# The opening of an eight-core Hyena-plus-experts layer: one packed transfer of small vectors, taps handed over transposed, spectra placed between the first turned tiles, weight matrices handed over in chunks

### What is the reference?

```python
# x: (8, 2048, 1024); one sequence per core
def attn(x):                                   # order-2 Hyena, 128 taps per channel
    xn = layernorm(x, gamma, beta)
    v, x1, x2 = split(xn @ W_in + b_in)        # W_in: (1024, 3072)
    y = v.T
    for kern, xi in ((k0, x1.T), (k1, x2.T)):  # kern: (1, 1024, 128)
        y = fft_conv(y, kern, T) * xi
    return x + (y.T @ W_out + b_out)

def ffn(x):                                    # spikes -> 8 experts, top 2 -> decode
    flat = sigmoid(x @ enc_W + enc_b)          # (1024, 2048)
    cont = flat @ s2c_W + s2c_b                # 64 wide
    gates = top2(softmax(tanh(cont @ rW1 + rb1) @ rW2 + rb2))
    out = sum(gates[e] * (relu(cont @ We1[e] + be1[e]) @ We2[e] + be2[e]) for e in range(8))
    return layernorm(sigmoid(sigmoid(out @ c2s_W + c2s_b) @ dec_W + dec_b), ln_g, ln_b)

x = x + layernorm(attn(layernorm(x)))
x = x + layernorm(ffn(layernorm(x)))
```

### What was edited?

The host hands over (1) the constants as one matrix `cC`; (2) twelve small vectors and matrices as one matrix `small`, loaded with one transfer on ScalarE's queue; (3) the taps transposed, in `taps`; (4) the four large matrices with each 512x256 quarter stored as 128 rows of 1024, so that a row of the buffer is one run of 4 KB in place of four of 1 KB. ScalarE issues the loads of `small`, of the cosine and sine matrices and of the taps first of all, then runs one small activation, and normalizes a tile ahead of evicting the tile before. The spectra follow the turned tiles, one half each; ScalarE evicts the cosine part and VectorE the sine part. VectorE takes the statistics of a tile between evictions of earlier ones.

```diff
 SHAPES: W_in, W_out, enc_W, dec_W
+def tiled(w):
+    k, m = w.shape
+    return np.ascontiguousarray(w.reshape(k // 512, 4, 128, m // 256, 256).transpose(0, 3, 2, 1, 4)
+                                ).reshape(k // 512, m // 256, 128, 1024)
 def quarter(kind, g, i, j, sub):
-    w, k = weights(kind)
-    r = i * (k // 2) + sub * 512
-    c = g * 512 + j * 256
-    return w[r:r + 512, c:c + 256].rearrange("(kc p) m -> p kc m", p=128)
+    w, k, c = weights(kind)
+    return w[i * (k // 1024) + sub, c + 2 * g + j]
...
 # TensorE
-        def turn_taps(cj):
...
         def spectra(cj, half):
-            pe.wait_ge(*at("taps_ev", 1, 1))
-            if cj or half:
-                pe.wait_ge(*at("kev", cj - (half == 0), 1 - half, 1))
+            bank = SPECTRA_BANK[cj, half]
+            pe.wait_ge(*at("taps%d" % cj))
...
         for t in range(2):
             turn_xn(0, t, 0)
             turn_xn(0, t, 1)
+            if t == 0:
+                pe.wait_ge(*at("fourier"))
+            spectra(0, t)
...
                             for t in (2, 3):
                                 turn_xn(0, t, 0)
                                 turn_xn(0, t, 1)
-                        if h == 0 and n in (5, 7):
-                            turn_taps((n - 5) // 2)
-                        if h == 0 and n in (9, 11, 13, 15):
-                            spectra((n - 9) // 4, (n - 9) // 2 % 2)
+                                spectra(1, t - 2)
...
 # VectorE
+        dv.wait_ge(*at("x0", 0))
+        stats("ln12", 0, 0, utile(0))
         for t in range(NTQ):
-            dv.wait_ge(*at("x%d" % t, 0))
-            stats("ln12", 0, t, utile(t))
-        dv.wait_ge(*at("gb", 1))
-        for t in range(NTQ):
+            if t + 1 < NTQ:
+                dv.wait_ge(*at("x%d" % (t + 1), 0))
+                stats("ln12", 0, t + 1, utile(t + 1))
             to = blk(s_m, 2 * (t // 2) + 1)
+            dv.wait_ge(*at("small"))
             dv.wait_ge(*at("tp_xn", 0, t, 7))
...
+            spectrum(t // 2, t % 2)
...
 # ScalarE
+        ac.dma_start(s_sml[:, :], dsm[:, :]).then_inc(*dma("small"))
+        ac.dma_start(s_cons[:, 0:256], dcC[:, 0:256]).then_inc(*dma("fourier"))
+        for cj in range(2):
+            ac.dma_start(s_cv[:, 2048 + cj * 1024:][:, 0:1024], dtaps[cj]).then_inc(*dma("taps%d" % cj))
         ac.wait_ge(*at("memset"))
+        ac.activation(s_half[:, 3:4], ZERO, Act.Identity, bias=ZERO)
+        normed("ln12", 0, 0, utile(0), utile(0), 1).then_inc(*up("app", "xn", 0, 0))
         for t in range(NTQ):
-            normed("ln12", 0, t, utile(t), utile(t), 1).then_inc(*up("app", "xn", 0, t))
+            if t + 1 < NTQ:
+                normed("ln12", 0, t + 1, utile(t + 1), utile(t + 1), 1).then_inc(*up("app", "xn", 0, t + 1))
             if t == 0:
-                ac.wait_ge(*at("gb", 1))
+                ac.wait_ge(*at("small"))
             xn_turned(0, t, 0)
+            spectrum(t // 2, t % 2)
...
 # GpSimd
-        for i, (to, name) in enumerate(((s_gA, "L0_attn_gamma"), (s_bA, "L0_attn_beta"))):
-            gp.dma_start(to[:, :], dw[name].rearrange("(kc p) -> p kc", p=128), allow_slow_non_contiguous=True
-                         ).then_inc(*dma("gb", i))
         for t in range(NTQ):
             power("ln12", 0, t)
-        load(s_b2[:, :], dw["L0_attn_b_in"][2048:3072].rearrange("(c p) -> p c", p=128))
-        load(s_encb[:, :], dw["L0_ffn_enc_b"].rearrange("(mc p) -> p mc", p=128))
...
```

More of the change, by code:

```diff
@@ L66, in make_consts @@
     half = np.arange(128) % 64
[L67 to L72, removed]
+    parts = [F[0], F[1], G[0], G[1], np.eye(128), half[:, None] == half[None, :]]
+    return {"cC": np.ascontiguousarray(np.concatenate(parts, axis=1).astype(np.float32))}
+SMALL = (("L0_attn_gamma", 8), ("L0_attn_beta", 8), ("b2", 8), ("L0_ffn_enc_b", 16), ("L0_ffn_c2s_b", 16),
+         ("L0_ffn_be1", 64), ("L0_ffn_be2", 4), ("L0_ffn_s2c_b", 1), ("L0_ffn_rb1", 1), ("L0_ffn_rb2", 8),
+         ("L0_ffn_rW1", 64), ("L0_ffn_rW2", 8))
@@ new lines, with small, put @@
+SMALL_AT = {n: sum(w for _, w in SMALL[:i]) for i, (n, _) in enumerate(SMALL)}
+NSMALL = sum(w for _, w in SMALL)
+def small(w):
+    out = np.zeros((128, NSMALL), np.float32)
+    def put(name, rows, a):
+        a = np.asarray(a)
+        out[:rows, SMALL_AT[name]:SMALL_AT[name] + a.shape[1]] = a
+    for name in ("L0_attn_gamma", "L0_attn_beta", "L0_ffn_enc_b", "L0_ffn_c2s_b"):
+        put(name, 128, w[name].reshape(-1, 128).T)
+    put("b2", 128, w["L0_attn_b_in"][2048:3072].reshape(8, 128).T)
+    put("L0_ffn_be1", 128, w["L0_ffn_be1"].reshape(64, 128).T)
+    put("L0_ffn_be2", 128, w["L0_ffn_be2"].reshape(4, 128).T)
+    put("L0_ffn_s2c_b", 128, np.tile(w["L0_ffn_s2c_b"], 2)[:, None])
+    put("L0_ffn_rb1", 64, w["L0_ffn_rb1"][:, None])
+    put("L0_ffn_rb2", 128, np.tile(w["L0_ffn_rb2"][None, :], (128, 1)))
+    put("L0_ffn_rW1", 64, w["L0_ffn_rW1"])
+    put("L0_ffn_rW2", 64, w["L0_ffn_rW2"])
+    return out
@@ L75 @@
 SHAPES = [
     ("L0_attn_W_in", [D, 3 * D]), ("L0_attn_b_in", [3 * D]),
-    ("L0_attn_k0", [1, D, 128]), ("L0_attn_k1", [1, D, 128]),
-    ("L0_attn_gamma", [D]), ("L0_attn_beta", [D]),
     ("L0_attn_W_out", [D, D]), ("L0_attn_b_out", [D]),
[L80 to L84, removed]
@@ L85 @@
-    ("L0_ffn_We2", [8, D, 64]), ("L0_ffn_be2", [8, 64]),
-    ("L0_ffn_c2s_W", [64, 2048]), ("L0_ffn_c2s_b", [2048]),
+    ("L0_ffn_enc_W", [D, 2048]),
+    ("L0_ffn_s2c_W", [2048, 64]),
+    ("L0_ffn_We1", [8, 64, D]), ("L0_ffn_We2", [8, D, 64]),
+    ("L0_ffn_c2s_W", [64, 2048]),
     ("L0_ffn_dec_W", [2048, D]), ("L0_ffn_dec_b", [D]),
@@ L90 @@
 WEIGHTS = [n for n, _ in SHAPES]
+TILED = ("L0_attn_W_in", "L0_attn_W_out", "L0_ffn_enc_W", "L0_ffn_dec_W")
+def tiled(w):
+    k, m = w.shape
+    return np.ascontiguousarray(w.reshape(k // 512, 4, 128, m // 256, 256).transpose(0, 3, 2, 1, 4)
+                                ).reshape(k // 512, m // 256, 128, 1024)
 BANK_OF = {1: 0, 6: 0, 7: 0, 4: 0, 2: 1, 5: 2, 3: 2}
@@ L177, in _build @@
     dy = nc.dram_tensor("y", [T, D], F32, kind="ExternalOutput").ap()
[L178 to L182, removed]
+    dw = {n: nc.dram_tensor(n, [s[0] // 512, s[1] // 256, 128, 1024] if n in TILED else s, F32,
+                            kind="ExternalInput").ap() for n, s in SHAPES}
+    dcC = nc.dram_tensor("cC", [128, 768], F32, kind="ExternalInput").ap()
+    dsm = nc.dram_tensor("small", [128, NSMALL], F32, kind="ExternalInput").ap()
+    dtaps = nc.dram_tensor("taps", [2, 128, D], F32, kind="ExternalInput").ap()
     tw = nc.dram_tensor("tw", [4 * len(QUADS), 128, K1], F32, kind="Internal").ap()
@@ L205, in _build @@
     s_half = sb("s_half", 128, 4)
[L206 to L217, removed]
+    s_sml = sb("s_sml", 128, NSMALL)
     s_gt = sb("s_gt", 128, 128)
@@ L221, in _build @@
     F_R, F_I, G_R, G_I, IDENT, JOIN = (s_cons[:, i * 128:(i + 1) * 128] for i in range(6))
+    (s_gA, s_bA, s_b2, s_encb, s_c2sb, s_be1, s_be2, s_s2cb, s_rb1, s_rb2, s_rw1, s_rw2) = (
+        s_sml[0:64 if n in ("L0_ffn_rb1", "L0_ffn_rW1", "L0_ffn_rW2") else 128, SMALL_AT[n]:SMALL_AT[n] + w]
+        for n, w in SMALL)
     CHUNKS = chunk_order(NQ)
@@ L287, in weights @@
         if kind in PROJ:
-            return dw["L0_attn_W_in"][:, PROJ.index(kind) * D:(PROJ.index(kind) + 1) * D], 1024
+            return dw["L0_attn_W_in"], 1024, 4 * PROJ.index(kind)
         if kind == "out":
-            return dw["L0_attn_W_out"], 1024
+            return dw["L0_attn_W_out"], 1024, 0
         if kind == "enc":
-            return dw["L0_ffn_enc_W"], 1024
-        return dw["L0_ffn_dec_W"], 2048
+            return dw["L0_ffn_enc_W"], 1024, 0
+        return dw["L0_ffn_dec_W"], 2048, 0
     def quarter(kind, g, i, j, sub):
-        w, k = weights(kind)
-        r = i * (k // 2) + sub * 512
-        c = g * 512 + j * 256
-        return w[r:r + 512, c:c + 256].rearrange("(kc p) m -> p kc m", p=128)
-    def as_chunk(ap):
-        return ap.rearrange("p (kc m) -> p kc m", m=256)
+        w, k, c = weights(kind)
+        return w[i * (k // 1024) + sub, c + 2 * g + j]
     def stat(name, t):
@@ L315, in _build @@
     M1, M2, S12, REC = (s_gt[:, 96 + 4 * i:100 + 4 * i] for i in range(4))
+    SPECTRA_BANK = {(0, 0): 4, (0, 1): 2, (1, 0): 4, (1, 1): 2}
     def expert_bank(f, pair):
@@ L343, in blocks_in @@
         for m, (i, j) in enumerate(((0, 0), (0, 1), (1, 0), (1, 1))):
-            eng.dma_start(as_chunk(home(n)[m]), quarter(kind, g, i, j, sub)).then_inc(*dma("tw_in%d" % (n in (1, 3)), n, m))
+            eng.dma_start(home(n)[m], quarter(kind, g, i, j, sub)).then_inc(*dma("tw_in%d" % (n in (1, 3)), n, m))
     def sums_out(eng, n):
@@ L392, in load @@
             elif kind in PROJ and s == 0:
-                sp.dma_start(as_chunk(buf), quarter(kind, g, pr[0], pr[1], 0)).then_inc(*sem)
+                sp.dma_start(buf[:, :], quarter(kind, g, pr[0], pr[1], 0)).then_inc(*sem)
             elif pr in B_OF:
```

(76 more changed lines are left out.)

### What does the profiler show before the change?

How to read it: one execution, slowest core, us unless ns; L and a number is a source line. 1 busy time by engine, 2 the same in 40 slices (tenths; PEclk the granted TensorE clock), 3 DMA queues, 4 the chain that set the end, 5 groups by cost and what they waited for, 6 DMA issues and landing times.

```text
span 2346.4 us, 28111 instructions; the slowest of 8 cores (2324.4 to 2346.4 us)
## 1 busy us (share of the span) xinstructions
PE 2225.0 (95%) x9928; PEld 1671.6 (71%) x9928; DVE 738.3 (31%) x1246; ACT 492.0 (21%) x778; POOL 705.9 (30%) x570
## 2 busy tenths in 40 slices
PE   5999869999999999999999999999999999999994
PEld 5878557877484788878485678888667578884483
DVE  2445551122414441232423541222332432121004
ACT  2000013210203220440201330341110321135501
POOL 2564912210606240230513431131331713031022
PEclk9999987889999999999999999999999999999997
DMA  8896548684353556565245366564534366454242
GB/s 172 275 282 194 189 121 259 191 246 137 105 158 103 185 165 197 162 162 162 81 153 144 109 206 182 168 164 123 154 107 136 108 179 190 154 157 106 86 153 54
DMA packets 242279, 374.11 MB, mean 159 GB/s; under 512 B 53552, under 2 KB 182336, under 8 KB 242144
## 3 DMA queue, kind: packets, MB, share of 16 engines
q1 hardware_dynamic: 212800, 309.96, 44.6%
q10 hardware_dynamic: 24720, 47.59, 6.2%
q0 software_dynamic: 4624, 14.77, 3.5%
HBM read 315.58 MB, written 56.69 MB: 159 GB/s over the span
## 4 chain that ended last, share of the span: by engine, by line
PE 85%; DVE 3%; POOLq 2%; DMA 2%; ACT 2%; issue 2%; POOL 1%; DVEq 1%; ACTq 0%; SPq 0%
PE pb L587 34%; PE pb L582 21%; PE pb L756 5%; PE pb L772 5%; PE pb L640 5%; PE pb L724 3%; PE pb L725 2%; PE pb L792 1%; PE pb L636 1%; POOLq L1630 1%; PE pb L738 1%; PE pb L679 1%; PE pb L737 1%; PE pb L741 1%; PE pb L743 1%
## 5 line engine op out<-in xcount | busy, mean ns | idle before, releaser
L587 PE MATMUL pb<-s_ring,s_m 128*128 128x256 f32 x3072 | 677.4, 381 | 0.2 <-issue 0.2
L587 PEld LDWEIGHTS pb<-s_ring,s_m 128*128 128x128 f32 x3072 | 583.6, 191 | 89.5 <-issue 10.9
L582 PE MATMUL pb<-s_r,s_ring 128*128 128x256 f32 x1792 | 417.9, 394 | 6.8 <-ACT s_abc L1429 3.7
L582 PEld LDWEIGHTS pb<-s_r,s_ring 128*128 128x128 f32 x1792 | 350.4, 198 | 66.0 <-issue 16.4
L1455 ACT ACTIVATE s_hb<-pb,s_be 128x512 f32<-128x512 f32 x256 | 161.3, 684 | 618.1 <-PE pb L756 587.1
L1629 POOL TENSOR_TENSOR s_st<-s_st,s_half 128x1 f32<-128x1 f32 (+1 forms) x80 | 60.2, 752 | 740.0 <-DVE s_st L1070 740.0
L1639 POOL TENSOR_TENSOR s_cv<-s_cv 128x512 f32<-128x512 f32 x64 | 82.3, 1286 | 591.6 <-DVE s_cv L1125 591.6
L587 PE MATMUL pb<-s_ring,s_r 128*128 128x256 f32 x896 | 205.2, 385 | 5.3 <-DVE s_abc L1021 5.3
L587 PEld LDWEIGHTS pb<-s_ring,s_r 128*128 128x128 f32 x896 | 169.0, 192 | 50.1 <-issue 28.2
L1407 ACT ACTIVATE s_u<-s_u,s_st 128x1024 f32<-128x1024 f32 x65 | 79.2, 1236 | 354.4 <-issue 218.3
L582 PE MATMUL pb<-s_m,s_ring 128*128 128x256 f32 x672 | 148.0, 379 | 0.0
(11 more groups left out here) (163 smaller groups left out, 2227.5 us busy)
## 6 DMA issues: line engine op xcount, KB each, us to landing
s_ring<-tw SPq DMA_DIRECT2D x232, 512.0 KB, 3.4
s_ring<-L_attn_W_in SPq DMA_DIRECT2D x78, 512.0 KB, 7.4
s_ring<-L_ffn_enc_W SPq DMA_DIRECT2D x48, 512.0 KB, 3.8
s_ring<-L_ffn_dec_W SPq DMA_DIRECT2D x48, 512.0 KB, 3.9
s_ring<-L_ffn_We SPq DMA_DIRECT2D x32, 512.0 KB, 4.1
s_cv<-x SPq DMA_DIRECT2D x28, 512.0 KB, 9.8
s_ring<-L_attn_W_out SPq DMA_DIRECT2D x24, 512.0 KB, 8.0
s_u<-x SPq DMA_DIRECT2D x20, 512.0 KB, 4.8
```

What stands on the lines that cost most here:

```text
L582: mm = pe.matmul(bank[:, c * 256:(c + 1) * 256], w[:, kc * 256 + c * 128:kc * 256 + c * 128 + 128], a[:, ka * 256:(ka + 1) * 256], start=f ...
L587: mm = pe.matmul(bank[:, c * 256:(c + 1) * 256], a[:, ka * 256 + c * 128:ka * 256 + c * 128 + 128], w[:, kc * 256:(kc + 1) * 256], start=f ...
```

### What were the times without the change?

| what | us |
|---|---|
| median of 3 runs | 2349.4 |
| lowest, highest | 2332.08, 2376.14 |
| the profiled execution's own time | 2347.92 |
| its span on the slowest core | 2346.4 |
| TensorE busy in the span | 2225.0 (95%) |
| VectorE, GpSimd, ScalarE busy | 738.3, 705.9, 492.0 |
| chain that ended last: TensorE, DMA | 85%, 2% |

### Faster or slower?

Change in run time: -0.83%.

Over 21 runs of each kernel the ratio of after to before is 0.9917, with a 95% interval from 0.9892 to 0.9943; on the 2349.4 us of before that is 19.5 us less, about 2330 us. The forecast was 2334 us.

A forecast was written before the change was run, and what follows sets the result against it. Bound by tiles passing one by one up to about 36 us, then dense TensorE until about 200 us; 5 us from the opening, 6 and 4 us after 200 us: 2349 less 15, about 2334 us, range 2310 to 2352 us.

The forecast's parts named there:

- 5 us in the opening: Opening, up to the dense stretch: spectra, turnings and table load gained, less a later first tile; about 5 us gained.
- 10 us behind 200 us: After 200 us: 6 us from a shorter enc_W load and some 4 us from less idling and a better clock.
- about 4 us for the spectra: Four spectra, 6.9 us, leave the dense stretch for TensorE's gaps in the opening; half to two thirds hidden, about 4 us.
- 1.7 us for the turnings: Dense stretch of TensorE: two turnings of taps, 0.87 us each, vanish; 1.7 us gained.
- 1.2 us for the table load: Between GpSimd's power and the first normalization: the table load of 1.2 us goes ahead of the data.
- 2 us for a later first tile: Opening: the first x tile shares the DMA engines with 1.25 MB of taps and constants; 2 us charged.
- The 6 us for shorter loads of enc_W: After 200 us: runs of 4 KB take a third off the chain's enc_W load of 18.6 us; 6 us gained.
- The 4 us for a better clock: After 200 us: less TensorE idling and a better granted clock than 0.82 in 300 to 400 us; some 4 us, estimated.
- The feared mechanism: Opening: first spectra ahead of the second tile's transposes, late taps hold it up; 10 us lost, about 2352 us in all.

### Why the prediction came out right, and where its steps were wrong

The forecast was 15 us, 2334 us in all, from 5 us in the opening and 10 us behind 200 us. Measured are 19.5 us by the ratio and 11.4 us on cores that were not held back, 10.6 of them by the first plain product of x2, at 87 us. So the total was right by luck and the split was wrong: the opening gave twice its term, and what follows it gave about 1 us in place of 10.

**The main cause of the gain is an opening that is shorter for TensorE, and it has two parts: small vectors that came in one packed transfer, and TensorE work taken out of a stretch where TensorE never waits.** At the end of the kernel the packing is the larger part. With the small vectors in their own transfers again and the early activation left out, the spans of cores not held back were 6.7 us longer, of 11.4; with the spectra alone put back into their old places they were 3.7 us longer. At the first plain product of x2 it is the other way round, 3.7 and 5.3 us of 10.6. With the turnings of the taps, 1.7 us by their rows, these make up the 10.6 us; the turnings, which the host does now, were not tried by themselves. The changed kernel's spans were taken at another time than those of the others, and the packing's come from two runs, so a difference of about 2 us in them would be open.

In the kernel before, from about 36 us on, TensorE ran plain products back to back, and two turnings of taps (0.87 us each) and four spectra (1.72 us each) stood among them at full price, 8.6 us. After, those products run from 34.16 to 85.97 us uninterrupted.

This did not carry through by itself. With both the packing and the runs of 4 KB undone, and the transposed taps, the place of the spectra and the new order kept, the kernel was 6.4 us ahead at the first plain product of x2 and only 1.3 us ahead at its end.

**The term for the opening was undersized: 5 us forecast, 10.6 measured at that mark.** The forecast took about 4 us for the spectra, 1.7 us for the turnings and 1.2 us for the table load, and charged 2 us for a later first tile.

- The charge fell due in about half. With 1.25 MB of taps and constants asked for beside it, the first tile of x landed at 8.1 us in place of 6.9, in the median of eight cores. What this cost by itself was not tried.
- More of the spectra was hidden than the forecast took, 5.3 of 6.9 us. Before, the third and fourth tile went through ScalarE one after the other, as the chain of the slowest core before shows (PE is TensorE, ACT ScalarE; start us, us, what):

```profile
29.95 0.89 PE pb L658 x8
...
30.85 1.15 ACT s_m L1415 x3
32.00 1.13 ACT s_u L1407
...
33.37 0.85 PE pb L658 x6
```

TensorE turned tile three (L658), then ScalarE evicted it (L1415) and only then normalized tile four (L1407), and TensorE had 2.5 us without work. With the normalization done one tile ahead, TensorE goes from tile three over two spectra products straight to tile four, and the dense stretch starts at 35.1 us in the median as against 35.0 before, with all four spectra behind it. The sooner start without spectra is only about 2 us (33.0 us with them put back), which is their whole price in the opening.
- Packing was left out of the sum but for the table load. With the small vectors in their own transfers again and the early activation left out, the first normalization came at 15.3 us in place of 11.4 and the x2 product at 90.6 us in place of 86.9: 3.7 us. Of these the table load is 1.28 us of one chain's time, and GpSimd's gap between the two halves of its power 1.64 us (2.92 us on the slowest core before, 0.14 us after).

**The 6 us for shorter loads of enc_W did not come.** The load on the chain took 18.58 us before and 25.10 us after. With the matrices in runs of 1 KB again and all else changed, it was issued at 207.0 us and landed at 225.8 us, against 201.9 and 224.6 us with runs of 4 KB (medians of eight cores). Issued 5.1 us sooner, it landed 1.2 us sooner, which points to a wait behind what the queues already held. The Trainium skill, "DMA: Bandwidth & Descriptors", section Specifications, puts the least transfer for full rate at 512 B. By that both lengths are large enough and the length of the runs should not matter for the rate, and the trace agrees, with those landings. The packets fell from 242279 to 148391 and the time of the kernel by about 2 us (2318.1 against 2316.2 us on cores not held back): with runs of 1 KB six of eight cores waited 0.8 to 2.7 us for weight quarters, with runs of 4 KB none.

**The 4 us for a better clock came from misreading a row.** The profiled core before had a granted clock of 0.82 from 300 to 400 us. Another core of that run had 0.89 there and the slowest core after 0.88, with TensorE busy 80.4 and 79.8 of 100 us. The low clock belonged to a core that was held back for a while, not to the idle time of the stage: from 400 to 450 us it had 0.81 with TensorE busy for all of the 50 us, and the other core had 1.00.

**What came in their place behind 200 us** is about 1 us on cores not held back (11.4 at the end, 10.6 at the mark). The packing's part lies here as much as in the opening. With the small vectors apart, DMA moved almost nothing from about 31 to 49 us, a load of W_out landed 20.1 us after its issue in place of 8.8, four of eight cores waited about 6 us for VectorE after 80 us, and the spans were 6.7 us longer than with the change, more than the 3.7 us at the mark. So the packed transfer not only starts the opening sooner; by these rows it also lets the loads for the sums of quarters through once TensorE runs ahead. How much of it is the early activation stays open, as both were undone together.

**The feared mechanism** was that spectra ahead of the second tile's transposes would hold up the opening, for about 2352 us (its own terms, 10 us more and 8.6 us less, give 2351). A part of it exists. The first normalization came 3.1 us sooner in the median (11.4 us against 14.5) and yet the first plain product came 1.6 us later (24.5 against 22.9). With the spectra alone put back it came at 22.2 us, so their place cost 2.4 us there; the taps were not late, as the first spectrum followed the first tile's transposes without a gap on the profiled core. In the end it cost no more than the sooner data had brought, since the dense stretch did not start later.

### What carries over to other kernels?

Work of an engine is free only where that engine waits: look in the chain for the stretch in which the bounding engine has no gap, and move what is not its main work into the gaps ahead of it. Here the engine beside it worked one item ahead, so that the gaps filled with work; that order was not tried by itself. A lead won early has to be fed: 6.4 us at an early mark shrank to 1.3 us at the end where the loads behind it did not keep up. Read the clock, the landings and the spans of several cores, and more than one execution, before a row of the slowest core goes into a sum. Fewer and longer packets are not worth their number: ask which of them fill the queues for long while moving few bytes.

### What did the runs show of the hardware?

The small transfers filled the DMA engines far beyond their bytes. DMA of the kernel before, first 140 us (queue, packets, MB, share of 16 engines' time; then the issue, KB, us to landing):

```profile
q0 software_dynamic: 592, 0.09, 10.1%
...
s_ring<-L_attn_W_in SPq DMA_DIRECT2D x19, 512.0 KB, 15.1
...
s_be<-L_ffn_be POOLq DMA_DIRECT2D x1, 32.0 KB, 18.8
```

GpSimd's queue took 10.1% of the engines' time for 0.09 MB, and one vector of 32 KB, fetched in single elements, landed after 18.8 us where a quarter of 512 KB took 15.1. From 30 to 40 us the engines were busy for 0.79 of the time and moved 22 GB/s. All of these vectors packed into one transfer of 103 KB landed 3.1 us after their issue (profiled core after). The Trainium skill's bound named above ("DMA: Bandwidth & Descriptors", Specifications), 512 B for full rate, is far over the packets of that queue, some 150 bytes each by these numbers, and the trace agrees: 22 GB/s at a DMA share of 0.79 in that stretch, against 223 GB/s at 0.83 in the ten microseconds behind it.

The length of the runs showed in the issuing queue and hardly in the landing. Seven loads of 512 KB on SyncE's queue in the opening (core 6; start us, us), with runs of 1 KB and then of 4 KB:

```profile
4.88 18.20 SPq L414 DMA_DIRECT2D s_ring<-L_attn_W_in  x7
```

```profile
4.92 7.32 SPq L409 DMA_DIRECT2D s_ring<-L_attn_W_in  x7
```

In the median of eight cores the seventh landed at 32.3 us with runs of 1 KB and at 30.7 us with runs of 4 KB.
